# Conv-shaped attention, two layers on 8 cores: the last key block of chunks 2 and 3 summed by TensorE instead of being added, with new engine orders

## The chip, the cores and the metric

The kernel runs on all 8 cores of one Trainium2 chip. Every core runs the same program on one image of the batch of 8. The metric is device microseconds of the slowest core. Each core has TensorE (PE), VectorE (DVE), ScalarE (ACT), GpSimd (POOL) and SyncE (SP), which issues DMAs.

## The reference

Input is x of 8 x 256 x 32 x 32, so each core has 256 channels by 1024 positions. Layer 0 is a group norm, 8-head self-attention with 32 channels a head, an output projection and a residual. Layer 1 is one attention over all positions with 32-channel queries and keys and 256-channel values, scaled by gamma, and a residual.

```
h = groupnorm(x) * gn_w + gn_b
q, k, v = split(qkv_w @ h + qkv_b)             # 8 heads, 32 channels each
w = softmax((q * s)^T (k * s)), s = 32 ** -0.25   # 1024 x 1024 for each head
x = x + proj_w @ (v w^T) + proj_b
q, k, v = Wq @ x, Wk @ x, Wv @ x
x = gamma * (v softmax(q^T k)^T) + x
```

The softmax needs, for each query, the maximum over all keys, the exponentials, and the sum of the exponentials over all keys.

## The kernel before, in words

**Layer 0.** The 8 heads are two groups of 4, and the queries two halves of 512, which gives four *chunks* (group, half), numbered 0 to 3 in the code: (0,0), (1,0), (0,1), (1,1). The title's second and third chunk are 1 and 2. For each chunk and head:
- *Maxima.* A score tile with queries on the partitions (`M`, L631, 128 x 512) is made only so that VectorE can take its row maximum (L909). The maxima of a chunk are collected (`MC`, L1027), transposed on TensorE (`T`, L656), negated and split into two parts (L943, L945), and sent by SP (L508) into two extra rows of the stacked queries.
- *Scores.* A second tile with keys on the partitions (`S`, L544) has the maximum already taken off by those rows. ScalarE turns each half unit into exponentials (`E`, L756). A *unit* is one key block of 128 keys and one pair of heads, 1024 columns; its exponentials go to one of 13 buffers of `probs`. A buffer is free again once its unit has been multiplied and added.
- *Products.* For each key block, four matmuls of 32 output columns, one a head, multiply values by exponentials (`PV`, L556). Each float32 matmul appears as two records in the trace, so one step is 8 records.
- *Sums over keys.* The exponentials of the 8 key blocks are added elementwise into an accumulator `acc` of the head pair, by GpSimd (`A`, L860) or by VectorE (`A`, L1060). Then TensorE sums over the partitions with a small matrix `pick` (`SUM`, L571). Matmuls with `pick` may also take exponentials of a block directly from `probs`, into the same PSUM totals (`ST`, L571): 16 matmuls, 32 records. VectorE inverts the totals (L1041), TensorE spreads them over the channels (`SPREAD`, L644), and VectorE multiplies (L920).

The table `ADDER` says who adds each key block of each chunk: `P` GpSimd, `V` VectorE, `T` TensorE directly. Block 0 is read together with block 1 and needs no entry. After a query half comes the projection (`P`, L665, L951), then keys and queries (`QK1`, L671) and values (`VT1`, L678, L971) of layer 1.

**Layer 1** has one head and four chunks of 256 queries, with products split into high and low parts (L594), and row maxima by L912.

**What sets the order.** There is no scheduler at run time. Each engine has a few chains of steps (`M`, `S`, `V` for the products, `Z` for direct terms and sums, `U`, `F`, `X`, ...), and the strings in `TURNS` say, engine by engine, how many steps of which chain come next. `banks` gives the PSUM bank of every step that takes one, 8 banks in all. Semaphores enforce what depends on what: a step that takes a bank waits for the last reader of it, an exponential waits for the reuse of its `probs` buffer. Engines work through their own order and never overtake.

A direct term and the wait of the sum read:

```
def direct_term(ci, blk):
    wait_exp(pe, unit_no(ci, blk, 1))
    term = [probs[:, unit_no(ci, blk, pair) % PRING, :] for pair in range(2)]
    add_to_totals(ci, blk, term).then_inc(s_direct, 1)

def before(ci, blk):
    return max(b for b in range(blk) if ADDER[ci][b] != "T")
```

`sum_up` waits for the add of block `before(ci, 8)`; an exponential that reuses a buffer waits for the direct term if its old block was `T`, else for its add.

Of the kernel before, what the change touches and what calls it, by code (L numbers as in the profile page):

```python
# [31 lines left out]
C, T = 256, 1024  # L32
# [26 lines left out]
PRING = 13  # L59
HRING = 4  # L60
BANKS = 8
ADDER = ("-PPPPPPP","-PPPPPVV","-PPPPPVV","-PVVVVVT")
PIECES = 4
PIECE = HALF // PIECES
CONSTS = 9
# [2 lines left out]


TURNS = {  # L70
# [17 lines left out]
}  # L88

# [31 lines left out]
def unit(n):  # L121

    ci, i = n // UNITS, n % UNITS
    return (ci, i % SB, i // SB) if IN_PAIRS[ci] else (ci, i // 2, i % 2)
# [13 lines left out]
def adds(who):  # L138

    return [(ci, blk, pair) for ci, blk, pair in map(unit, range(L0_UNITS)) if ADDER[ci][blk] == who]  # L140

# [11 lines left out]
    "Z": [e for ci in range(len(CHUNKS))  # L153
          for e in [("ST", ci, blk) for blk in range(1, SB) if ADDER[ci][blk] == "T"] + [("SUM", ci)]],
    "U": [("SPREAD", ci) for ci in range(len(CHUNKS))] +
# [68 lines left out]
def attention(nc, x, qkv_wT, qkv_b, gn_w, gn_b, proj_wT, proj_b, wq3T, wk3T, wvT, gamma, ident_in, gavg_in, pick_in, onto_in, out):  # L224
# [19 lines left out]
    with ExitStack() as ctx:  # L244
# [163 lines left out]
        def wait_add(eng, ci, blk, pair):  # L408

            who = ADDER[ci][blk]  # L410
            if who == "P":
# [3 lines left out]
            else:  # L415
                eng.wait_ge(s_addd[ci, pair], 16 * ADDER[ci][:blk + 1].count("D"))

        def before(ci, blk):

            return max(b for b in range(blk) if ADDER[ci][b] != "T")  # L420

        def wait_added(eng, n):

            ci, blk, pair = unit(n)
            if ADDER[ci][max(blk, 1)] == "T":
                eng.wait_ge(s_direct, direct.index((ci, blk)) + 1)
# [716 lines left out]
```

## Time and profile before

| | us |
|---|---|
| median of 3 runs | 214.56 |
| lowest and highest | 212.65, 229.5 |
| profiled execution | 212.77 |
| its span on the slowest core | 211.0 |
| TensorE busy | 198.2 |
| VectorE busy | 169.1 |
| GpSimd busy | 127.7 |
| ScalarE busy | 109.6 |

The profile page is one execution on its slowest core. Its span runs from the first to the last instruction; the execution's own time is 1.77 us longer. A group row names line, engine, operation, output and inputs, count, busy time, mean ns of one, and the idle time ahead with what ended it. TensorE's busy time overlaps within itself, since the ends of matmuls are modelled; the distance from one start to the next says what a matmul costs in a row.

### The profile page before, as it was taken

The numbers are of one execution on the slowest core, as the hardware profiler recorded it, in microseconds if no ns is written. First come the engines' busy times: TensorE is split into PE (matmuls) and PEld (weight loads), VectorE is DVE, ScalarE is ACT, GpSimd is POOL, SyncE is SP. The second block draws the span as 40 slices with busy tenths as digits, with TensorE's granted clock in tenths as the row PEclk, the third lists the DMA queues.
The fourth block names the chain that finished last, engine by engine and source line by source line (L and its number), as shares of the span: only waits on it lengthen the run. The fifth ranks groups of instructions, "written<-read, shape, count | busy, mean of one in ns | idle before, by whom it ended". The sixth has DMA issues, their size and how long they took to land.

```text
span 211.0 us, 3430 instructions; the slowest of 8 cores (208.8 to 211.0 us)
## 1 busy us (share of the span) xinstructions
PE 198.2 (94%) x1235; PEld 131.7 (62%) x1235; DVE 169.1 (80%) x275; ACT 109.6 (52%) x207; POOL 127.7 (61%) x80
## 2 busy tenths in 40 slices
PE   8989859799999999999999999989999989999993
PEld 8884328656855355546445556455444668999993
DVE  1452598698999999996699877999995689999963
ACT  2053300785656149449478576587800446886420
POOL 8620730579999999999969999604000004779720
PEclk9969996999999999999999999999999999999999
DMA  6760692392243014000000000000000000001021
GB/s 133 230 191 13 139 233 66 69 220 86 54 103 73 0 46 100 12 0 6 0 0 0 6 0 0 2 5 0 3 0 0 0 3 0 0 3 51 0 99 53
DMA packets 8449, 10.56 MB, mean 50 GB/s; under 512 B 2864, under 2 KB 5168, under 8 KB 8432
## 3 DMA queue, kind: packets, MB, share of 16 engines
q1 hardware_dynamic: 6784, 7.38, 13.3%
q0 software_dynamic: 1072, 2.89, 5.8%
q8 instruction: 10, 0.16, 0.3%
q10 hardware_dynamic: 576, 0.07, 0.3%
q14 instruction: 7, 0.06, 0.1%
HBM read 2.92 MB, written 1.05 MB: 19 GB/s over the span
## 4 chain that ended last, share of the span: by engine, by line
PE 74%; DVE 11%; DMA 7%; ACT 4%; issue 2%; ACTq 1%; SPq 0%; DVEq 0%
PE psum L631 15%; PE psum L544 15%; PE psum L556 14%; PE psum L594 6%; PE psum L708 5%; DMA qkvb<-in_qkv_b 4%; PE psum L717 4%; DVE mpart L912 4%; PE psum L665 3%; DVE qs L1068 3%; DMA qs<-part_lo 3%; PE psum L571 2%; PE psum L522 2%; PE psum L644 2%; PE psum L671 2%
## 5 line engine op out<-in xcount | busy, mean ns | idle before, releaser
L756 ACT ACTIVATE probs<-psum 128x512 f32<-128x512 f32 x144 | 77.3, 609 | 36.4 <-PE psum L544 29.6
L909 DVE TENSOR_REDUCE mpart<-psum 128x1 f32<-128x512 f32 x128 | 79.1, 679 | 10.3 <-PE psum L631 10.3
L860 POOL TENSOR_TENSOR acc<-acc,probs 128x1024 f32<-128x1024 f32 x28 | 67.1, 2415 | 2.1 <-ACT probs L756 0.5
L631 PE MATMUL psum<-ks,qs 96*128 96x512 f32 x128 | 44.8, 427 | 3.4 <-DMA qs<-part_lo 1.2
L544 PE MATMUL psum<-qs,ks 98*128 98x512 f32 x128 | 45.2, 422 | 0.8 <-ACT probs L756 0.7
L631 PEld LDWEIGHTS psum<-ks,qs 96*128 96x128 f32 x128 | 23.3, 192 | 18.7 <-ACT probs L756 7.0
L544 PEld LDWEIGHTS psum<-qs,ks 98*128 98x128 f32 x128 | 22.7, 189 | 17.9 <-ACT probs L756 7.3
L556 PE MATMUL psum<-probs,vt 128*32 128x512 f32 x256 | 32.2, 599 | 0.0
L881 POOL TENSOR_TENSOR acc<-probs 128x1024 f32<-128x1024 f32 x4 | 10.0, 2489 | 34.2 <-ACT ks L758 34.2
L860 POOL TENSOR_TENSOR acc<-probs 128x1024 f32<-128x1024 f32 x8 | 19.9, 2503 | 12.8 <-ACT probs L756 12.8
L1060 DVE TENSOR_TENSOR acc<-acc,probs 128x1024 f32<-128x1024 f32 x18 | 24.6, 1385 | 0.7
L594 PE MATMUL psum<-ks 128*128 128x256 f32 x64 | 18.8, 294 | 0.2 <-issue 0.2
L594 PE MATMUL psum<-qs,ks 128*128 128x256 f32 x64 | 18.1, 282 | 0.0
L594 PE MATMUL psum<-ks,qs 128*128 128x256 f32 x64 | 18.0, 282 | 0.0
L522 PE MATMUL psum<-probs 128*128 128x128 f32 x80 | 13.4, 343 | 1.3 <-POOL probs L841 1.0
L708 PE MATMUL psum<-h,wqkv 128*128 128x512 f32 x32 | 14.5, 594 | 0.0
L1068 DVE TENSOR_TENSOR qs<-probs,ks 128x512 fp32r<-128x512 f32 x16 | 14.2, 929 | 0.0
L522 PEld LDWEIGHTS psum<-probs 128*128 128x128 f32 x80 | 12.8, 255 | 1.5 <-POOL probs L841 1.0
L556 PEld LDWEIGHTS psum<-probs,vt 128*32 128x32 f32 x256 | 6.5, 109 | 11.3 <-issue 8.8
L594 PEld LDWEIGHTS psum<-ks 128*128 128x128 f32 x64 | 12.2, 190 | 0.6 <-ACT ks L758 0.6
L594 PEld LDWEIGHTS psum<-qs,ks 128*128 128x128 f32 x64 | 12.2, 191 | 0.1
L594 PEld LDWEIGHTS psum<-ks,qs 128*128 128x128 f32 x64 | 12.2, 190 | 0.0
(100 smaller groups left out, 231.4 us busy)
## 6 DMA issues: line engine op xcount, KB each, us to landing
y<-in_x SPq DMA_DIRECT2D x4, 256.0 KB, 5.4
qs<-part_hi SPq DMA_DIRECT2D x16, 64.0 KB, 2.0
qs<-part_lo SPq DMA_DIRECT2D x16, 64.0 KB, 2.0
ks<-attn POOLq DMA_DIRECT2D x8, 128.0 KB, 4.3
qs<-attn SPq DMA_DIRECT2D x16, 64.0 KB, 2.0
ks<-part_lo POOLq DMA_DIRECT2D x7, 128.0 KB, 4.3
ks<-part_hi POOLq DMA_DIRECT2D x6, 128.0 KB, 4.6
out<-attn SPq DMA_DIRECT2D x3, 256.0 KB, 2.2
```

What stands on the lines that cost most here:

```text
L522: mm(psum[:, BANKS - 1, 0:P], ones, ones, start=True, stop=True)
L544: mm(dst, ks[g][0:ROWS, j, blk * P:(blk + 1) * P], qs[g][0:ROWS, c, j, :], start=True, stop=True).then_inc(s_st, 1)
L556: last = mm(pv[CH * j:CH * (j + 1), :], vt[:, blk, g * P + CH * j:g * P + CH * (j + 1)], probs[:, unit_no(ci, blk, j // 2) % PRING, (j % 2 ...
L594: last = mm(dst, v[:, blk, m * P:(m + 1) * P], p, start=(opens and blk == 0 and v is vt1_hi and p is hi), stop=(blk == SB - 1 and v is vt1 ...
L631: last = mm(dst, qs[g][0:STACK, c, j, tb * P:(tb + 1) * P], ks[g][0:STACK, j, half * HALF:(half + 1) * HALF], start=True, stop=True)
L708: last = mm(dst, wqkv[:, k, col:col + P], h[:, k, n * HALF:(n + 1) * HALF], start=(k == 0), stop=(k == KT - 1))
L756: last = nc.scalar.activation(probs[:, n % PRING, part], src, ACT.Exp)
L860: pool.tensor_tensor(a, first, probs[:, n % PRING, :], ALU.add).then_inc(s_addp, 1)
L881: pool.tensor_tensor(*dst, src, ALU.add).then_inc(s_add1, 1)
L909: last = dve.reduce_max(mpart[:, TB * j + tb, half:half + 1], filled_bank, AX.X)
L1060: dve.tensor_tensor(a, first, probs[:, n % PRING, :], ALU.add).then_inc(s_addv, 1)
L1068: dve.tensor_tensor(probs_lo[:, i % HRING, part], probs[:, n % PRING, part], probs_hi[:, i % HRING, part].bitcast(F32), ALU.subtract).then ...
```

## The change

In `ADDER`, block 7 of chunks 1 and 2 turns from `V` to `T`: VectorE no longer adds its exponentials, and TensorE takes them directly into the totals. The orders of all engines but GpSimd, and the bank table, are new. The functions are untouched. Of the tables a line or two stand here.

```diff
-ADDER = ("-PPPPPPP","-PPPPPVV","-PPPPPVV","-PVVVVVT")
+ADDER = ("-PPPPPPP","-PPPPPVT","-PPPPPVT","-PVVVVVT")
...
-    "scalar": ("F6 X F X E11 X E2 F E3 X E3 F E30 C E19 C E7 R E36 C E3 D E7 W E7 C D W2 E2 W E6 R C E6 R E C E "
-               "R C R2 "),
+    "scalar": ("F7 E X E5 X E7 F E2 X E X E14 F E17 C E26 C E36 R E4 W E15 C D C D W2 E2 W E6 R E4 C E2 C E R E "
+               "C R3 "),
...
-    "sync": ("Q6 T2 Q2 T Q6 T Q4 T3 O5 "),
+    "sync": ("Q5 T Q2 T Q2 T Q5 T Q4 T3 O5 "),
```

ScalarE at the start of the exponentials, before (L802 copies values, L798 makes the high parts, L756 is the exponential):

```order
12 L798 ACTIVATE attn<-psum,qkbs 128x512 x2
13 L802 COPY vt<-psum 128x4x128
14 L798 ACTIVATE attn<-psum,qkbs 128x512
15 L802 COPY vt<-psum 128x4x128
16 L756 ACT_TABLE_LOAD
17 L756 ACTIVATE probs<-psum 128x512 x11
```

and now:

```order
12 L798 ACTIVATE attn<-psum,qkbs 128x512 x3
13 L756 ACT_TABLE_LOAD
14 L756 ACTIVATE probs<-psum 128x512
15 L802 COPY vt<-psum 128x4x128
16 L756 ACTIVATE probs<-psum 128x512 x5
17 L802 COPY vt<-psum 128x4x128
```

The table load and the first exponential now stand ahead of both value copies.

TensorE around the sum of chunk 1 (L571 with `acc` is the sum, with `probs` the direct term; L556 the products), before:

```order
137 L556 MATMUL psum<-probs,vt 32x512 x4
138 L544 MATMUL psum<-qs,ks 128x512 x4
139 L631 MATMUL psum<-ks,qs 128x512
140 L571 MATMUL psum<-acc,pick 32x128 x16
141 L556 MATMUL psum<-probs,vt 32x512 x4
142 L656 MATMUL psum<-ident,mcol 8x128
```

and now:

```order
138 L556 MATMUL psum<-probs,vt 32x512 x12
139 L571 MATMUL psum<-probs,pick 32x128 x16
140 L656 MATMUL psum<-ident,mcol 8x128
141 L571 MATMUL psum<-acc,pick 32x128 x16
142 L544 MATMUL psum<-qs,ks 128x512 x3
```

The direct term stands behind a run of three product steps, with the sum close behind. Over the whole order the 32-column work stands in 21 runs before and in 13 now.

VectorE at the end of layer 0, before (L1060 adds, L1041 inverts the totals):

```order
66 L1060 TENSOR_TENSOR acc<-acc,probs 128x1024
67 L951 SCALAR_TENSOR_TENSOR y<-psum,outb,y 128x512
68 L943 TENSOR_SCALAR mrow<-psum 8x128
69 L945 SCALAR_TENSOR_TENSOR mrow<-psum,mrow 8x128
70 L1060 TENSOR_TENSOR acc<-acc,probs 128x1024 x6
71 L963 TENSOR_TENSOR ks<-psum,ks 32x512
72 L966 TENSOR_TENSOR qs<-psum,qs 32x512
73 L1041 RECIPROCAL recs<-psum 128x128
74 L1060 TENSOR_TENSOR acc<-acc,probs 128x1024 x7
```

and now:

```order
63 L1060 TENSOR_TENSOR acc<-acc,probs 128x1024 x5
64 L971 TENSOR_TENSOR qs<-psum,ks 128x512
65 L1041 RECIPROCAL recs<-psum 128x128
66 L1060 TENSOR_TENSOR acc<-acc,probs 128x1024 x7
67 L920 TENSOR_TENSOR attn<-attn,psum 128x512
68 L1041 RECIPROCAL recs<-psum 128x128
69 L963 TENSOR_TENSOR ks<-psum,ks 32x512
70 L966 TENSOR_TENSOR qs<-psum,qs 32x512
```

There are two adds fewer here, and the remainders of layer 1's keys and queries (L963, L966) stand behind all adds instead of between them.

## Rows read from the trace of the kernel before

**Rows 1.** The page, busy time, share of the span, instructions of each engine.
```profile
PE 198.2 (94%) x1235; PEld 131.7 (62%) x1235; DVE 169.1 (80%) x275; ACT 109.6 (52%) x207; POOL 127.7 (61%) x80
```

**Rows 2.** Busy time by stretch: length, then PE, PEld, DVE, ACT, POOL, clock, DMA.
```profile
41.80:95.70 53.90, 53.78 (x301) 30.68 (x302) 50.76 (x87) 30.76 (x59) 50.52 (x27) 1.00 0.29 70
95.70:132.50 36.80, 36.80 (x223) 20.10 (x222) 29.49 (x47) 26.39 (x52) 34.63 (x15) 1.00 0.01 2
132.50:158.00 25.50, 24.44 (x227) 12.83 (x225) 24.52 (x25) 15.50 (x30) 5.04 (x3) 1.00 0.01 2
171.60:190.70 19.10, 18.81 (x138) 17.49 (x138) 18.70 (x33) 13.86 (x28) 11.10 (x7) 1.00 0.01 2
```

**Rows 3.** Timeline of TensorE: start, length, engine, line, operation, count, idle time ahead.
```profile
68.26 1.92 PE L556 MATMUL psum<-probs,vt 128*32 128x512 f32 x16
70.12 0.74 PE L631 MATMUL psum<-ks,qs 96*128 96x512 f32 x2
...
96.23 1.07 PE L556 MATMUL psum<-probs,vt 128*32 128x512 f32 x8
97.23 0.50 PE L544 MATMUL psum<-qs,ks 98*128 98x512 f32 x1
97.57 0.40 PE L631 MATMUL psum<-ks,qs 96*128 96x512 f32 x1
97.81 0.40 PE L544 MATMUL psum<-qs,ks 98*128 98x512 f32 x1
...
105.94 0.39 PE L631 MATMUL psum<-ks,qs 96*128 96x512 f32 x1
106.26 1.06 PE L556 MATMUL psum<-probs,vt 128*32 128x512 f32 x8
...
153.14 1.06 PE L571 MATMUL psum<-probs,pick 128*32 128x128 f32 x32
154.02 1.90 PE L556 MATMUL psum<-probs,vt 128*32 128x512 f32 x16
```

**Rows 4.** VectorE: its largest group from 41.8 to 95.7, and timeline rows.
```profile
L909 DVE TENSOR_REDUCE mpart<-psum 128x1 f32<-128x512 f32 x78 | 47.5, 678 | 2.4 <-PE psum L631 2.4
...
42.36 8.46 DVE L909 TENSOR_REDUCE mpart<-psum 128x1 f32<-128x512 f32 x14 [1.19 <-PE psum L631]
51.79 0.28 DVE L943 TENSOR_SCALAR mrow<-psum 8x128 fp32r<-8x128 f32 x1 [0.76 <-PE psum L656]
73.51 0.28 DVE L943 TENSOR_SCALAR mrow<-psum 16x128 fp32r<-16x128 f32 x1 [0.45 <-PE psum L656]
```

**Rows 5.** Timeline at the start of the exponentials.
```profile
34.19 2.80 PE L717 MATMUL psum<-wqkv,h 128*128 128x128 f32 x16
39.08 0.27 PE L656 MATMUL psum<-ident,mcol 128*4 128x128 f32 x1
39.88 1.28 ACT L756 ACT_TABLE_LOAD   x1
41.83 0.98 PE L631 MATMUL psum<-ks,qs 96*128 96x512 f32 x3 [1.06 <-ACT probs L756]
```

**Rows 6.** Adds: durations min/median/max of all on VectorE, then one on each engine.
```profile
L1060 DVE TENSOR_TENSOR acc<-acc,probs x18: 1162/1226/3586, 104.9 to 154.7; 128x1024 f32<-128x1024 f32 x18
...
132.65 3.59 DVE L1060 TENSOR_TENSOR acc<-acc,probs 128x1024 f32<-128x1024 f32 x1
132.78 2.37 POOL L860 TENSOR_TENSOR acc<-probs 128x1024 f32<-128x1024 f32 x1
```

**Rows 7.** Timeline: last maximum of chunk 2, last projection, start of layer 1.
```profile
94.97 0.69 DVE L909 TENSOR_REDUCE mpart<-psum 128x1 f32<-128x512 f32 x1 [0.43 <-PE psum L631]
163.11 0.75 DVE L951 SCALAR_TENSOR_TENSOR y<-psum,outb,y 128x512 f32<-128x512 f32 x1 [0.96 <-PE psum L665]
164.01 1.93 PE L671 MATMUL psum<-y,wqk 128*96 128x512 f32 x4 [0.94 <-DVE y L951]
170.56 0.43 DVE L933 CAST mrow<-psum 2x256 fp32r<-2x256 f32 x1 [0.58 <-PE psum L660]
```

26 rows, old and new, of the table TURNS are left out of this document.

## The prediction, made before the changed kernel had run

> **What bounds the kernel now.** I read the page's busy shares first, then the busy time by stretch, then the timelines of TensorE and VectorE. TensorE is busy 94% of the span and VectorE 80% [rows 1]. That average hides a change of pace-setter [rows 2]. From 41.8 to 95.7 us both engines are full: VectorE works 50.76 of 53.9 us, nearly all on the 78 row maxima of L909. From 95.7 to 132.5 TensorE has no idle time at all while VectorE is idle for 7.3 us. From 132.5 to 158 both are above 95%. So four VectorE additions, which is what the change takes away, are worth something only where VectorE is late, and 32-column matmuls, which it adds, cost their full time from 95.7 on.
>
> **What it removes and adds.** "Add" below is one VectorE addition of 1024 columns. Four go (block 7 of chunks 1 and 2, two head pairs each): 4 x 1.226 = 4.9 us of VectorE by the median [rows 6]. Two fall among maxima between 105 and 115 us, where VectorE has idle time, so they are worth nothing there; the other two stand in the pile that ends the first layer. In their place TensorE gets two direct terms. From the start of the present one to the next step is 154.02 - 153.14 = 0.88 us [rows 3], so +1.76 us of TensorE.
>
> **Runs of product steps.** The new order also groups the 32-column work (products L556, sums L571) into fewer runs. One step alone takes 97.23 - 96.23 = 1.00 us, two take 70.12 - 68.26 = 1.86, so a further step costs 0.86 and the run itself 0.14. The score matmul behind a run reaches its successor after 0.34, where 97.81 - 97.57 = 0.24 is the spacing in a row, so 0.10 more; the one ahead of a run takes 106.26 - 105.94 = 0.32, so 0.09 more [rows 3]. A run costs 0.14 if only the first part is real, 0.33 if all three are. Counted in the two orders, 21 runs become 13, with the term of chunk 2 as a run of its own. Eight fewer give -1.1 to -2.6 us. I take 0.33: the pattern repeats at each run. The Trainium skill (TensorEngine Tiling (Array Packing), "Key Properties") says that changing the tiling mode drains the TensorE. By that rule a direct term placed alone pays the drain as well as its 0.88 us, and the count of runs matters more than the count of steps; the rows agree in that a run costs more than its steps.
>
> **The VectorE-paced part, to 95.7 us.** Neither order has an add here, so only order counts.
> - Start. Today ScalarE copies the second value block, then loads its table (1.28 us) and only then takes the first exponential; TensorE waits 1.06 us for a bank and VectorE 1.19 us for a maximum [rows 4, 5]. The new ScalarE order puts the first exponential, and with it the table, ahead of both value copies, and SP sends the first row of maxima (L508) ahead of three query copies it stood behind. The wait should go: -1.2. From 34.19 to the transposition at 39.08 TensorE now needs 4.9 us; in the new order the same stretch is 1.72 (two projections), three score matmuls at 0.24 and one value block of 1.8, so 4.2. Up to another 0.6; I take 0.3. Together -1.5, bounds 0 and -1.8.
> - Projection remainders. VectorE is idle 0.76 and 0.45 us behind the maxima of a chunk, until the transposed maxima are there [rows 4]. The new order puts a 0.7 us remainder (L955) into each gap. At most -0.7 and -0.45; I take -0.9 in all, bounds 0 and -1.15. The maxima reach the query rows later by up to 0.7 us; the next chunk's first scores are eight or more steps off, which hides it.
> - Longer runs. Two runs of three product steps (2 x 0.86 + 1.00 = 2.7 us plus the edges, 3.0) now stand in this part. VectorE can live on the four or five maxima issued ahead (0.61 us each, 47.5/78), some 2 to 3 us less what it has already eaten. I take 0.9 lost in the two, bounds 0 and 2.0.
>
> Sum up to 95.7: -1.5 (bounds -2.95 and +2.0).
>
> **The TensorE-paced part, 94.7 to 163.1 us** (from the last maximum of chunk 2 to the end of the last output projection) [rows 7]. Counted in the orders, today it holds 110 score-type matmuls, 24 product or sum steps and 13 runs; the new one 105, 28 and 8. The rest is the same work. The difference is -5 x 0.235 (two scores done earlier, three maxima moved behind the projection) + 0.86 (a product step moved in) + 3 x 0.88 (the two direct terms and the first sum, moved in) - 5 x 0.33 = -1.2 + 0.9 + 2.6 - 1.65 = +0.7 us. With a run at 0.14 it is +1.7. So this part is longer, unless waits go. Between 132.5 and 158 TensorE is idle 25.5 - 24.44 = 1.06 us [rows 2]; its waits there are for exponentials, whose buffers are freed by adds, and for the last add. Two adds of 1.226 fewer in that pile, and exponentials that no longer need them before they may reuse a `probs` buffer, should take most of it: -1.0. Bounds: 0, and -2.8 if waits that hide under modelled matmul ends go too.
>
> **The add that takes 3.59 us.** One add ran from 132.65, and GpSimd's add from 132.78 for 2.37; 1.226 + 2.37 = 3.6 [rows 6]. So an add can lose a whole GpSimd add. The Trainium skill (SBUF — State Buffer, "SBUF: two separate sides") calls the port pair that the two share an exclusive lock held for the whole instruction; this trace agrees. In the new order GpSimd should be through its additions for chunk 2 and the first of chunk 3 by the time the adds start. That frees VectorE for 2.4 us, but ahead of the sum of chunk 2, where TensorE comes later anyway, so I count nothing.
>
> **Behind the projection.** Three maxima matmuls (0.7 us) now follow it. TensorE waits 0.94 us there for VectorE [rows 7], which covers them; their 2.4 us on VectorE end as the casts that it waits for are ready. A value remainder (L971) now fills the 0.58 us gap before the first transposed maximum: up to -0.6. From 171.6 to 190.7 nothing is removed. I count 0, bounds -0.6 and +0.5.
>
> **Sum.** -1.5 + 0.7 - 1.0 + 0 = -1.8 us. The profiled execution took 212.77 us (span 211.0 and 1.77 around it), so 211.0 us. The median of the three runs is 214.56, 1.8 above that execution; I forecast against the profiled one.
>
> **Rivals.**
> 1. *All small gains come (18%).* Start, gaps and waits at their good ends, long runs hidden: -2.95 + 0.7 - 2.8 = -5.0, with 0.5 given back in the last stage: 208.2 us. For it: both engines are so full that each hole costs. Against: eight small terms would have to go one way.
> 2. *Nothing comes of it (20%).* The early gain is real but TensorE, full from 95.7 on, has 0.7 to 1.7 us more to do, and the waits it had move elsewhere: -1.5 + 1.7 = 212.9. For it: the zero idle time in [rows 2].
> 3. *Long runs starve VectorE (12%): slower.* In the VectorE-paced part the runs of three steps, with the transposition behind one of them, leave VectorE dry. No gain at the start, +2.0 there, +0.7 behind, no wait gone: 215.5 us. With the +0.7 and the -1.0 of the forecast it is slower than before once VectorE's idle time up to the last maximum of chunk 2 is over 0.3 us above today's 3.1 us; without the -1.0, at once. For it: VectorE was full with runs of one and two steps.
> The forecast itself, 209.7 to 212.4, has 50%.
>
> **Range and chances.** The range runs from 208.0 (rival 1's value, just inside) to 215.2, which leaves out the outer part of rivals 1 and 3. About 2% (4.3 us) is what a measurement of this kernel can tell from no change. Faster by over 2% means below 208.5: half or more of rival 1, 13%. Slower by over 2% means above 217: the tail of rival 3, and a stall that I don't see, 5%. Within 2%: 82%.
>
> **What would show it.** The first exponential should start near 38 us, not 41.2, and the last maximum of chunk 2 near 93.5, not 95.0. There should be 64 more L571 matmul records (32 for each term), each term some 0.9 us. VectorE's adds should number 14. The idle times of 0.76 and 0.45 behind the chunk maxima should be gone. TensorE should be nearly free of idle time from 95 to 160, and the last projection should end near 161.3. I am wrong if VectorE's idle time up to 95 grows, if TensorE waits for banks in the last ten adds, or if the second layer (158 to 211) changes by over a microsecond.

## The result, and the profile after

The changed kernel took **220.07 us** (median of four runs, 219.5 to 220.98). The kernel before took 212.65 and 214.56 in the two executions that the ratio uses; the ratio is 1.031, 95% interval [1.021, 1.041]: slower. The forecast was 211.0 with a range up to 215.2. Executions in which half of the chip ran at a lower clock, which come with either kernel, are left out of all ratios, and where too few others were left, no ratio is given.

The page of the changed kernel: the busy shares, the granted clock in 40 slices, and the group of VectorE's adds.

```profile
PE 196.2 (90%) x1299; PEld 136.4 (63%) x1299; DVE 172.3 (79%) x271; ACT 108.8 (50%) x207; POOL 126.4 (58%) x80
PEclk9999997999999999999995599999999999999999
L1060 DVE TENSOR_TENSOR acc<-acc,probs 128x1024 f32<-128x1024 f32 x14 | 30.1, 2164 | 0.7
```

Against [rows 1], TensorE has 64 records more, as the two terms want, and is less busy. The 14 adds of VectorE cost 30.1 us, where 14 at the 1.226 us of [rows 6] would cost 17.2. TensorE's granted clock is at half for two slices.

The adds of chunk 1 in the timeline of the slowest core: VectorE's first, GpSimd's (POOL), then TensorE's.

```profile
104.44 13.44 DVE L1060 TENSOR_TENSOR acc<-acc,probs 128x1024 f32<-128x1024 f32 x1
...
98.15 7.07 POOL L860 TENSOR_TENSOR acc<-acc,probs 128x1024 f32<-128x1024 f32 x3
105.19 4.71 POOL L860 TENSOR_TENSOR acc<-probs 128x1024 f32<-128x1024 f32 x2
109.86 6.93 POOL L860 TENSOR_TENSOR acc<-acc,probs 128x1024 f32<-128x1024 f32 x3
125.40 11.73 POOL L860 TENSOR_TENSOR acc<-acc,probs 128x1024 f32<-128x1024 f32 x5 [8.62 <-ACT probs L756]
...
118.62 1.93 PE L571 MATMUL psum<-probs,pick 128*32 128x128 f32 x32 [8.89 <-DVE mpart L909]
121.15 0.37 PE L656 MATMUL psum<-ident,mcol 128*8 128x128 f32 x1 [0.60 <-DVE mcol L1027]
121.45 1.94 PE L571 MATMUL psum<-acc,pick 128*32 128x128 f32 x32
```

One add of VectorE takes 13.44 us. An add that waits for GpSimd shows as busy in the trace, so its start is the time at which it asks: here 104.44, while GpSimd adds without a pause. TensorE meanwhile waits 8.9 us ahead of the direct term. GpSimd's additions end near 105.2, 107.5, 109.9, 112.2 and 114.5, and VectorE gets in at none of these ends. It gets in when the row stops, at 116.79: 116.79 + 1.2 is within 0.1 us of 104.44 + 13.44. By then VectorE has issued no maximum, TensorE has no bank to write scores to, ScalarE has no scores to exponentiate, and GpSimd runs out of exponentials: the row ends because it has starved the engine that feeds it. All eight cores show it (13.4 to 13.7 us).

The kernel before asked at the same place. Its first add of chunk 1 began while GpSimd's row was about to stop. GpSimd's rows there:

```profile
98.17 7.05 POOL L860 TENSOR_TENSOR acc<-acc,probs 128x1024 f32<-128x1024 f32 x3
107.39 5.71 POOL L860 TENSOR_TENSOR acc<-probs 128x1024 f32<-128x1024 f32 x2 [2.17 <-ACT probs L756]
```

GpSimd stood still for 2.17 us, from 105.2 to 107.4, waiting for the exponentials of chunk 2. In the new order it has nothing to wait for there, and the pause is gone.

The granted clock around the stall (columns as in [rows 2]):

```profile
112.00:116.00 4.00, 0.00 (x0) 0.00 (x0) 4.00 (x1) 0.00 (x0) 4.00 (x3) 0.77 0.00 0
116.00:120.00 4.00, 1.38 (x28) 1.41 (x32) 4.00 (x4) 0.00 (x0) 0.79 (x1) 0.50 0.00 0
120.00:124.00 4.00, 3.40 (x47) 2.15 (x40) 2.07 (x6) 0.00 (x0) 0.00 (x0) 0.50 0.03 7
```

The clock fell to 0.50, the lower level of 1.2 GHz, at about 114.6, while TensorE still stood idle, and rose again at about 124.2. So the first 5.6 us of TensorE's new work, from 118.6 on, ran at 0.50. A term took 1.93 us there, against 1.06 in [rows 3].

What was forecast for the stretches before and behind (VectorE, then ScalarE):

```profile
51.11 0.75 DVE L955 SCALAR_TENSOR_TENSOR part_lo<-psum,qkbs,part_hi 128x512 fp32r<-128x512 f32 x1
51.78 0.27 DVE L943 TENSOR_SCALAR mrow<-psum 8x128 fp32r<-8x128 f32 x1
93.32 0.63 DVE L909 TENSOR_REDUCE mpart<-psum 128x1 f32<-128x512 f32 x1
93.98 0.19 DVE L1027 TENSOR_REDUCE mcol<-mpart 128x16 f32<-128x32 f32 x1
170.08 0.75 DVE L951 SCALAR_TENSOR_TENSOR y<-psum,outb,y 128x512 f32<-128x512 f32 x1 [0.96 <-PE psum L665]
...
38.03 1.28 ACT L756 ACT_TABLE_LOAD   x1
39.33 0.60 ACT L756 ACTIVATE probs<-psum 128x512 f32<-128x512 f32 x1
```

The table load with the first exponential, and the last maximum of chunk 2, came 1.85 and 1.65 us earlier than in [rows 5, 7]; the first gap of [rows 4] is filled. The last projection is 7.0 us later than in [rows 7]. So the early part gained at least what was forecast, and everything lost was lost between 95 and 170.

### The profile page after: what moved, and what is told of

Same layout as the page of the kernel before. It is cut to its first block, busy times and chain, and to the rows that moved or that the text cites. A ratio compares the mean times of both kernels' runs of the same rounds, so it can differ in the third digit from the quotient of the medians.

```text
span 217.7 us, 3550 instructions; the slowest of 8 cores (213.5 to 217.7 us)
## 1 busy us (share of the span) xinstructions
PE 196.2 (90%) x1299; PEld 136.4 (63%) x1299; DVE 172.3 (79%) x271; ACT 108.8 (50%) x207; POOL 126.4 (58%) x80
## 3 DMA queue, kind: packets, MB, share of 16 engines
HBM read 2.92 MB, written 1.05 MB: 18 GB/s over the span
## 4 chain that ended last, share of the span: by engine, by line
PE 73%; DMA 9%; DVE 7%; issue 6%; ACT 2%; SPq 1%; DVEq 0%
PE psum L544 14%; PE psum L631 12%; PE psum L556 11%; PE psum L594 11%; PE psum L708 6%; DMA wqkv<-in_qkv_wT 4%; PE psum L665 3%; PE psum L571 3%; DMA qs<-part_lo 3%; PE psum L717 2%; PE psum L534 2%; PE psum L644 2%; PE psum L671 2%; DVE mpart L909 2%; PE psum L678 2%
## 5 line engine op out<-in xcount | busy, mean ns | idle before, releaser
L756 ACT ACTIVATE probs<-psum 128x512 f32<-128x512 f32 x144 | 77.0, 614 | 52.3 <-PE psum L544 44.7
L860 POOL TENSOR_TENSOR acc<-acc,probs 128x1024 f32<-128x1024 f32 x28 | 66.0, 2377 | 10.7 <-ACT probs L756 9.1
L631 PEld LDWEIGHTS psum<-ks,qs 96*128 96x128 f32 x128 | 24.2, 195 | 13.2 <-DVE mpart L909 3.1
L544 PEld LDWEIGHTS psum<-qs,ks 98*128 98x128 f32 x128 | 24.1, 192 | 13.0 <-issue 4.4
L1060 DVE TENSOR_TENSOR acc<-acc,probs 128x1024 f32<-128x1024 f32 x14 | 30.1, 2164 | 0.7
L556 PE MATMUL psum<-probs,vt 128*32 128x512 f32 x256 | 30.3, 596 | 0.0
L881 POOL TENSOR_TENSOR acc<-probs 128x1024 f32<-128x1024 f32 x4 | 9.8, 2452 | 34.1 <-ACT ks L758 34.1
L860 POOL TENSOR_TENSOR acc<-probs 128x1024 f32<-128x1024 f32 x8 | 19.0, 2380 | 12.3 <-ACT probs L756 12.3
L594 PE MATMUL psum<-ks 128*128 128x256 f32 x64 | 18.8, 294 | 0.2 <-issue 0.2
L556 PEld LDWEIGHTS psum<-probs,vt 128*32 128x32 f32 x256 | 7.2, 109 | 13.8 <-issue 10.7
L1068 DVE TENSOR_TENSOR qs<-probs,ks 128x512 fp32r<-128x512 f32 x16 | 13.6, 877 | 0.1
L522 PE MATMUL psum<-probs 128*128 128x128 f32 x80 | 11.8, 313 | 1.0 <-POOL probs L841 1.0
L594 PEld LDWEIGHTS psum<-ks 128*128 128x128 f32 x64 | 12.2, 190 | 0.5 <-issue 0.5
L594 PEld LDWEIGHTS psum<-qs,ks 128*128 128x128 f32 x64 | 12.2, 191 | 0.1
L571 PE MATMUL psum<-probs,pick 128*32 128x128 f32 x96 | 4.1, 323 | 8.9 <-DVE mpart L909 8.9
```

The lines of the kernel that those rows point to most:

```text
L522: mm(psum[:, BANKS - 1, 0:P], ones, ones, start=True, stop=True)
L544: mm(dst, ks[g][0:ROWS, j, blk * P:(blk + 1) * P], qs[g][0:ROWS, c, j, :], start=True, stop=True).then_inc(s_st, 1)
L556: last = mm(pv[CH * j:CH * (j + 1), :], vt[:, blk, g * P + CH * j:g * P + CH * (j + 1)], probs[:, unit_no(ci, blk, j // 2) % PRING, (j % 2 ...
L571: last = mm(totals[CH * j:CH * (j + 1), 0:PIECE], pick[:, q, :], term[j // 2][:, col:col + PIECE], start=(opens and q == 0), stop=(blk == ...
L594: last = mm(dst, v[:, blk, m * P:(m + 1) * P], p, start=(opens and blk == 0 and v is vt1_hi and p is hi), stop=(blk == SB - 1 and v is vt1 ...
L631: last = mm(dst, qs[g][0:STACK, c, j, tb * P:(tb + 1) * P], ks[g][0:STACK, j, half * HALF:(half + 1) * HALF], start=True, stop=True)
```

## The experiments

Theory 1 through all of them: VectorE's add is held out by GpSimd's row, and a pause in the row ends it. Rivals: the long runs of product steps starve VectorE, or the direct terms themselves cost more.

**GpSimd stands back once.** Its addition A(2,1,0), the one at 105.19, waits until VectorE has made both adds of A(1,6).

```diff
 def own_add(ci, blk, pair):
+    if (ci, blk, pair) == (2, 1, 0):
+        pool.wait_ge(s_addv, adds("V").index((1, 6, 1)) + 1)
```

> The changed kernel, with one wait more: GpSimd waits for both VectorE adds of key block 6 of chunk 1 before it begins its additions for chunk 2. Theory 1 (a VectorE add that asks while GpSimd's additions follow each other without a wait gets its turn only when that row of additions ends): the 13.4 us add falls to 1.2 to 3.6 us, TensorE's wait of 8.9 us at the direct term and the half clock behind it go, and the kernel gains 8 to 10 us on the changed one, to 0.98 to 1.00 of the kernel before. Theory 2 (the add waits on something in the new order, such as a buffer or the products, and is only shown as busy): the add stays near 13 us and the time stays at about 1.03. Theory 3 (the lower clock comes first and slows the rest): the half clock stays in the records from about 112 us on.

Two executions took 209.91 and 210.39 us. The same kernel again:

> The kernel with GpSimd's wait ahead of its additions for chunk 2 once more, since too few of its runs could be compared. Theory 1: 0.985 to 0.995 of the kernel before, from 209.91 and 210.39 us against 212.05 for the fastest of before.

Ratio 0.987 [0.982, 0.992], median 210.58: with one wait more, the changed kernel beats the one before. The second run's timeline on core 2, VectorE then GpSimd:

```profile
100.36 2.02 DVE L1062 TENSOR_TENSOR acc<-acc,probs 128x1024 f32<-128x1024 f32 x1
127.41 11.16 DVE L1062 TENSOR_TENSOR acc<-acc,probs 128x1024 f32<-128x1024 f32 x5
...
104.84 4.72 POOL L862 TENSOR_TENSOR acc<-probs 128x1024 f32<-128x1024 f32 x2 [3.55 <-ACT probs L756]
109.52 18.73 POOL L862 TENSOR_TENSOR acc<-acc,probs 128x1024 f32<-128x1024 f32 x8
128.21 2.35 POOL L862 TENSOR_TENSOR acc<-probs 128x1024 f32<-128x1024 f32 x1
134.45 3.03 POOL L862 TENSOR_TENSOR acc<-probs 128x1024 f32<-128x1024 f32 x1 [3.89 <-ACT probs L756]
```

The add that took 13.44 takes 2.02, and the granted clock is 1.00 from 100 to 136 us, so Theories 2 and 3 fall. But the five adds of chunk 2 take 11.16 in place of some 6: asked at 127.41, in the tenth addition of a row of eleven that began at 104.84, VectorE loses the end at 128.2 and gets in when the row stops at 130.56; the add of [rows 6] lost an end at the same place. TensorE stands idle from 137.6 to 139.2, and its clock falls at about 139.3 on that core:

```profile
136.00:140.00 4.00, 2.29 (x11) 0.89 (x5) 4.00 (x4) 2.06 (x4) 1.49 (x1) 0.92 0.00 0
140.00:144.00 4.00, 3.91 (x7) 1.95 (x7) 3.79 (x5) 1.70 (x3) 0.00 (x0) 0.50 0.00 0
```

**The wait two additions later**, at A(2,2,0), so that the row goes on for two additions behind VectorE's request.

> As the run before, but GpSimd's wait stands two additions later, ahead of key block 2 of chunk 2. Theory 1: the long add ends when the two additions of key block 1 have ended, so it takes about two GpSimd additions more than in the run before, 6 to 7 us instead of 13.4, TensorE waits 2 to 4 us, and the kernel is 5 to 8 us faster than the changed one. A lock that is passed on after each GpSimd addition would give an add of at most 3.6 us here. Theory 2: 13 us again.

One execution took 213.24 us, and no ratio is given. Core 1, with its clock at 1.00 throughout the stretch, then the clock on core 0:

```profile
101.12 6.53 DVE L1062 TENSOR_TENSOR acc<-acc,probs 128x1024 f32<-128x1024 f32 x1
...
101.86 4.70 POOL L862 TENSOR_TENSOR acc<-probs 128x1024 f32<-128x1024 f32 x2
110.11 11.72 POOL L862 TENSOR_TENSOR acc<-acc,probs 128x1024 f32<-128x1024 f32 x5 [3.55 <-DVE acc L1062]
...
112.00:116.00 4.00, 4.00 (x27) 2.95 (x20) 1.65 (x2) 2.15 (x5) 4.00 (x3) 0.50 0.01 2
```

6.53 = 106.56 - 101.12 + 1.1: VectorE gets in when the row stops, here after two additions; the add takes 6.5 to 6.8 us on all eight cores. Behind it TensorE's clock fell to 0.50 on seven of them, core 0 among them, and stayed at 1.00 on core 1 alone.

**The two halves of the change.** First the terms alone: the orders of before, two terms in TensorE's (each `Z` that is followed by the sum becomes `Z2`), four adds out. Then the new orders alone, with block 7 added by VectorE and no terms.

```diff
-ADDER = ("-PPPPPPP","-PPPPPVV","-PPPPPVV","-PVVVVVT")
+ADDER = ("-PPPPPPP","-PPPPPVT","-PPPPPVT","-PVVVVVT")
```

> The orders of the kernel before, with the two direct terms put just ahead of their sums and the four adds left out, nothing else moved. Theory 1: GpSimd has its gap of 2.2 us at 105 us as before, the two adds of chunk 1 fall into it and take 1.2 us each, no long add, clock at full. TensorE has 1.8 us more and VectorE 4.9 less, so 0.99 to 1.01 of the kernel before. If instead the direct terms themselves cause the stall, a long add or a TensorE wait of several us appears and it is 1.02 or more.

> The new orders of the changed kernel with key block 7 of chunks 1 and 2 added by VectorE as before (the four adds stand right behind those of block 6), without the two direct terms. Theory 1: the order brings the adds into GpSimd's row of additions, so the first add of chunk 1 again takes 12 us or more, and the kernel is 1.03 to 1.05 of the kernel before. If the direct terms cause it, the long add is gone and the time is 0.99 to 1.01.

Terms alone: ratio 1.004 [1.000, 1.009], no change. Orders alone: 1.066 [1.058, 1.074], worse than the 1.03 to 1.05 expected: without a direct term to do, TensorE stands idle for 13.6 us there, against 8.9 + 0.6. Terms alone first, orders alone behind:

```profile
106.05 2.62 DVE L1060 TENSOR_TENSOR acc<-acc,probs 128x1024 f32<-128x1024 f32 x2
108.49 4.78 POOL L860 TENSOR_TENSOR acc<-probs 128x1024 f32<-128x1024 f32 x2 [2.04 <-ACT probs L756]
...
104.20 13.32 DVE L1059 TENSOR_TENSOR acc<-acc,probs 128x1024 f32<-128x1024 f32 x1
104.82 4.73 POOL L859 TENSOR_TENSOR acc<-probs 128x1024 f32<-128x1024 f32 x2
```

The pause of 2.04 us is there with the old orders and gone with the new, and the lockout goes with it. The terms and the adds left out are no cause; the order is.

**The start alone**, in the kernel before: the new order up to the exponentials, nothing else.

> The kernel before with only the start reordered as in the changed one: the first value block and its copy earlier, the last key projection later, the first exponential and its table ahead of both value copies, and the first row of maxima sent ahead of three query copies. All adds by VectorE as before. The prediction put 1.5 us on this: the last maximum of chunk 2 at 93.5 and the time at 0.993. If the early gain is taken up again in the part that TensorE paces, the last maximum is earlier and the time the same (0.998 to 1.002). If the adds at 105 us lose their gap in GpSimd's row, a long add appears and it is slower.

Ratio 0.995 [0.991, 0.999], about -1.1 us: the start term of the forecast (-1.5) comes, most of it. From the start of VectorE's first maximum to the end of chunk 2's last it takes 67.9 to 68.9 us on the eight cores, against 69.4 to 70.6 before.

**A second wait of GpSimd**, as in the first experiment, before A(3,1,0) too.

> As that one, and GpSimd also waits for VectorE's adds of block 6 of chunk 2 before its first addition for chunk 3. In the run with one wait the five adds there took 11.26 us instead of 6.1, asked for 0.9 us before GpSimd ended its second last addition, with one more right behind. Theory 1: the first add of the five takes up to 2.4 us less and the run about 8.5 instead of 11. TensorE is what ends last there, since VectorE waits 2.0 us for the sum of chunk 3, so the time gains at most 1 us on the kernel with one wait: 0.98 to 0.995 of the kernel before. If VectorE set the end of layer 0, it would gain 2.4.

Ratio 0.991 [0.987, 0.995], no better than one. VectorE's adds became 3.08 for two and 5.87 for three, but between them it now waited 2.6 us for GpSimd, which had been made late.

**The lock by itself.** A program of its own, with rows of GpSimd additions and an add of VectorE asked for behind the first of each.

> The lock by itself; this kernel computes nothing of the reference and copies x to the output. On every core GpSimd runs rows of 128x1024 additions in SBUF, and VectorE asks for one such addition (1.2 us alone) behind the first of the row, after 0 to 3 filler maxima from PSUM of 0.6 us. Stages in order: rows of 6 with 0, 1, 2, 3 fillers; of 3 and of 9 with 1; of 6 in which each addition waits for the last one; four rows of 6 whose next addition is made ready by ScalarE about 1.8, 0.8, 0.8 and 0.4 us ahead of the end of the running one (fillers 1, 1, 2, 1); last, 8 additions of VectorE in a row with one of GpSimd in between. Theory 1 (held to the end of the row): the add takes about 1.2 us and the rest of the row, so about 13, 12.4, 11.8, 11.2 us in the first four stages, 5.3 with a row of 3, 19.5 with a row of 9. Rival (passed on at each end): never over 3.6 us, whatever the length. From the kernel before, where adds of 1.38 and 1.61 us stood between GpSimd additions that ScalarE had made ready late, theory 1 expects the last two or three paced rows to let VectorE in at 3.6 us or less. In the last stage, as the run of seven adds with 1.1 us more shows, GpSimd's addition gets in at the next end and takes at most 3.6 us.

My theory in its first form, that a row is always held to its end, fell. In every one of these stages VectorE got in at the next end, after 1.2 to 3.3 us. The other way round the next end is enough too. Here VectorE has the row, and GpSimd puts one addition in:

```profile
170.30 12.06 DVE L115 TENSOR_TENSOR vec_acc<-vec_acc,vec_src 128x1024 f32<-128x1024 f32 x8 [9.21 <-POOL pool_acc L82]
172.86 3.38 POOL L82 TENSOR_TENSOR pool_acc<-pool_acc,pool_src 128x1024 f32<-128x1024 f32 x1 [2.65 <-DVE vec_acc L115]
```

Eight adds alone would be 9.8 us; the addition of GpSimd, 2.33, is inside the 12.06.

**Is it the age of the row?**

> A program of its own that copies x to the output and computes nothing of the reference. Twelve stages, each a row of 12 GpSimd additions (fp32, 128 x 1024, some 2.33 us each) that begins after a pause; VectorE asks for one such addition (1.2 us alone) only after 1, 2, 4, 6 or 8 additions of the row have ended, with variants at 8: none or two other operations ahead of it, each GpSimd addition waiting for the one just before it (own), a second wait long met (two), ScalarE writing SBUF all along (act), a short pause of GpSimd before its seventh addition (gap), and in the last stage 26 maxima of VectorE during the row ahead of its addition. Theory A (the row's age decides: the longer GpSimd has run without a pause, the less it lets go): asked after 1 or 2 additions VectorE's addition takes 1.3 to 3.3 us as in the micro program before; asked after 6 or 8 it takes what is left of the row, 8 to 14 us; own and gap bring it back to 2 to 3 us; act, two and the maxima change nothing. Theory B (the age is nothing, something else of the real kernel holds VectorE out): every stage gives 1.2 to 3.3 us, with the possible exception of act, two or the one with maxima, and whichever of them gives 8 us or more names the cause.

No. Asked behind 1, 2, 4, 6 or 8 additions VectorE needed 2.0 to 3.3 us, in all variants. The stage with 8 (VectorE, GpSimd):

```profile
146.50 2.73 DVE L107 TENSOR_TENSOR vec_acc<-vec_acc,vec_src 128x1024 f32<-128x1024 f32 x1
127.44 28.57 POOL L79 TENSOR_TENSOR pool_acc<-pool_acc,pool_src 128x1024 f32<-128x1024 f32 x12 [1.53 <-DVE top L111]
```

**Is it the other engines' traffic?**

> A program of its own that copies x to the output and computes nothing of the reference. Twelve rows of 12 GpSimd additions as in the micro program before, where VectorE's addition got in at the next end at every age of the row (2.66 to 3.34 us). Now work of the other engines runs beside the row, alone and together: ScalarE reading PSUM and writing SBUF, TensorE multiplying fp32 tiles out of SBUF, DMA copies within SBUF, and eight sources in turn, one of them shared with VectorE. Theory C (other engines' traffic pulls the parts of GpSimd apart, so that one always has the port): the stages with all of it give 8 us or more when asked after 8 additions, less when asked after 2, 2 to 3 us with the wait for the own last addition, and the row's additions stand 2.34 us or more apart in place of 2.30; one of the single stages shows which traffic does it. Theory D (traffic is nothing; in the real kernel the order of its waits or what precedes the addition holds it out): 2.6 to 3.4 us in every stage.

2.0 to 2.9 us in every stage. So rows of this kind are not enough, nor with that traffic beside them. (The copies by DMA ran on long behind the rows; the program's 634 us are theirs.) GpSimd's additions stood 2.30 us apart in these programs, against 18.78 / 8 = 2.35 in the changed kernel: what slows them in the real kernel wasn't reproduced.

**GpSimd waits for itself.** Every addition of GpSimd alternates between two accumulators, so it waits for the one before the last. It is now also made to wait for the last.

```diff
 def own_add(ci, blk, pair):
+    own = adds("P").index((ci, blk, pair))
+    if own:
+        pool.wait_ge(s_addp, own)
```

> The changed kernel with one wait more: each of GpSimd's additions of blocks waits until its own last addition has ended, in place of only the one before the last. Nothing else changes. Theory A (GpSimd's parts drift apart over a long row in which each may start the next addition before the others have ended the last, and then one of them always holds the port; a wait for its own last addition brings them together each time): the addition of 13.44 us at 104.44 becomes 2 to 3.6 us, the five at the end of chunk 2 take under 9 us, GpSimd's additions stand 2.4 to 2.5 us apart in place of 2.35, the granted clock stays near 1 between 116 and 124 us, and the time is 210 to 213 us, ratio 0.98 to 1.0. Theory B (VectorE is held out by something else in this kernel): the addition still takes 11 to 14 us, the clock falls to 0.50, and the time is 219 to 222 us, ratio 1.025 to 1.04.

> The kernel of the run before, once more, since the kernel before came out at 217.57 us there, with most of its runs disturbed, and no ratio could be formed. 210 to 214 us, ratio 0.98 to 0.995: the two halves of chunk 1's and chunk 2's adds come in between GpSimd's at 1.2 us each, and the rest of the change comes through as in the kernel where GpSimd stands back once (0.987).

Ratio 0.992 [0.984, 0.999] in the second run. The first run's core 5, GpSimd and VectorE:

```profile
86.62 21.10 POOL L863 TENSOR_TENSOR acc<-acc,probs 128x1024 f32<-128x1024 f32 x8
104.25 1.23 DVE L1063 TENSOR_TENSOR acc<-acc,probs 128x1024 f32<-128x1024 f32 x1 [0.39 <-POOL acc L863]
```

The lockout is gone though GpSimd never waits for VectorE; in the second run VectorE asked in the middle of an addition on four cores and got in after 2.8 to 3.2 us. But the row of eight takes 21.1 us (with one add of VectorE in it) in place of 18.8, and the ratio stays above that of the single waits below.

**One such wait, at three places.** At A(2,1,0), right behind VectorE's request; at A(1,5,0), two additions ahead of the end at which VectorE could get in; at A(1,3,0), six ahead. The changed kernel itself ran beside them, on the same chip.

```diff
 def own_add(ci, blk, pair):
+    if (ci, blk, pair) == (1, 5, 0):
+        pool.wait_ge(s_addp, adds("P").index((1, 5, 0)))
```

> The changed kernel with one wait: GpSimd's addition A(2,1,0), the one that started at 105.19, right behind VectorE's request at 104.44, waits for the one just before it. Theories C and F both expect VectorE in: 1.9 to 2.1 us in place of 13.44, time 211 to 215 us. If even so it stays out for 11 to 14 us, what let it in with a wait at every addition was that its request came in the pause itself (it started there on the end of GpSimd's addition), not the meeting of GpSimd's parts.

> The changed kernel with one wait: GpSimd's addition A(1,5,0), which started at 100.50 in the changed kernel, waits for the one just before it. VectorE's addition asks some 4 us later, in the middle of the next addition of GpSimd, with no pause of GpSimd at hand. Theory C (the parts of GpSimd drift apart over a long row, and one meeting puts them together for some additions): VectorE's addition takes 1.9 to 3.3 us in place of 13.44, the clock stays near 1, time 211 to 215 us. Theory F (without a pause exactly behind the request VectorE never gets in here): it takes 11 to 14 us and the time is 218 to 222 us.

> The changed kernel unchanged, on the chip of the other three of this call. If VectorE's addition at 104 takes 13.4 us here too and the ratio is near 1.03, the short additions in the kernels with a single wait come from the wait and not from the chip they ran on. If it takes 2 to 3 us here, the lockout is a matter of the chip, and nothing follows from the single waits.

> The changed kernel with GpSimd's addition A(2,1,0) waiting for the one just before it, now timed against the kernel before: its one time was 206.49, beside a before of 216.9. VectorE's addition takes 1.2 to 2.1 us, the five at the end of chunk 2 take 7.2 us (the request comes just behind an end of GpSimd's addition, so that it loses none) in place of 11.2 in the kernel where GpSimd stands back once. That is 4 us less in front of the last sums: ratio 0.965 to 0.985, 207 to 211 us. If those 4 us are hidden beside TensorE: 0.985 to 0.99.

> The same with the wait at A(1,5,0), two additions earlier. VectorE's addition takes 1.9 to 2.3 us with no pause of GpSimd behind the request, the five 7.4 us, ratio 0.965 to 0.99, the same as the kernel with the late wait to within 0.01.

> The same with the wait at A(1,3,0), four additions earlier still, so that some five additions without a meeting stand between it and VectorE's request. Theory C (the parts drift apart again with each addition): locked out again, 11 to 14 us, time 217 to 222 us, or let in after one or two lost ends, 4.5 to 7 us, if the drift takes that long; 2 to 3.3 us if one meeting lasts for more than five additions. Whichever it is, it is the number of additions that a meeting is good for in this kernel.

| kernel | time, us | ratio | first add |
|---|---|---|---|
| changed, again | 219.3, 219.6 | 1.029 [1.024, 1.034] | 13.3 to 13.6 |
| wait at A(2,1,0) | 206.5; again 207.6, 207.7 | none | 1.2 to 2.1 |
| wait at A(1,5,0) | 207.4; again 204.9, 207.1, 208.0 | 0.969 [0.960, 0.979] | 1.8 to 2.3 |
| wait at A(1,3,0) | 223.9, with two cores at a lower clock | none | 13.5 to 13.9 on six cores |

The adds in detail, core 2 of each: changed again, wait at A(2,1,0), at A(1,5,0), at A(1,3,0).

```profile
103.97 13.44 DVE L1060 TENSOR_TENSOR acc<-acc,probs 128x1024 f32<-128x1024 f32 x1
...
104.59 1.87 DVE L1062 TENSOR_TENSOR acc<-acc,probs 128x1024 f32<-128x1024 f32 x1
...
82.58 18.97 POOL L862 TENSOR_TENSOR acc<-acc,probs 128x1024 f32<-128x1024 f32 x8
101.52 6.67 POOL L862 TENSOR_TENSOR acc<-probs 128x1024 f32<-128x1024 f32 x2
100.37 2.26 DVE L1062 TENSOR_TENSOR acc<-acc,probs 128x1024 f32<-128x1024 f32 x1
127.83 7.40 DVE L1062 TENSOR_TENSOR acc<-acc,probs 128x1024 f32<-128x1024 f32 x5
...
82.41 19.00 POOL L862 TENSOR_TENSOR acc<-acc,probs 128x1024 f32<-128x1024 f32 x8
101.38 4.71 POOL L862 TENSOR_TENSOR acc<-probs 128x1024 f32<-128x1024 f32 x2
100.22 13.84 DVE L1062 TENSOR_TENSOR acc<-acc,probs 128x1024 f32<-128x1024 f32 x1
```

With the wait at A(1,5,0) there is no pause behind the request: the row of 8 ends at 101.55, and VectorE is in between it and the next (100.37 + 2.26 = 101.55 + 1.1). Two additions have passed since the wait. The five adds of chunk 2 take 7.40 there, in place of the 11.16 where GpSimd stands back once: they ask at 127.83, within GpSimd's last addition of the row (126.83 to 129.22), so there is no end to lose. With the same wait four additions earlier VectorE stays out, but for cores 6 and 7. Their granted clock was lower (0.81 on core 6 from 60 to 112 us), so the exponentials came late and GpSimd waited for them just ahead of VectorE's request; this is core 6:

```profile
109.01 5.69 POOL L862 TENSOR_TENSOR acc<-probs 128x1024 f32<-128x1024 f32 x2 [2.46 <-ACT probs L756]
111.00 1.46 DVE L1062 TENSOR_TENSOR acc<-acc,probs 128x1024 f32<-128x1024 f32 x1
```

**What is shown and what is not.** Shown in this kernel, with one added wait each and the changed kernel timed on the same chip: VectorE gets in at an end of GpSimd's additions if GpSimd pauses or waits for its own last addition at that end, or did so one or two additions before, and not if six or more have passed since. What a pause or such a wait sets right inside GpSimd is inference. The Trainium skill (GPSIMD Engine Reference, "2.1 Instruction dispatch") says that each of GpSimd's eight cores starts its share of the next instruction when its share of the last is done, and that completion holds back only what waits on the instruction's semaphore. By that rule the cores can drift apart along a row until one of them always has the port, and the traces fit: a wait for the own last addition lets VectorE in, and wears off. No run here shows the cores apart. What stays open is why the rows of the programs of their own, up to 12 additions long and with each addition waiting for the one before the last as here, never locked VectorE out. So the order is shown to be the cause in this kernel, and how GpSimd keeps VectorE out is not.

The kernel with the wait at A(1,5,0) beats both kernels, at 0.969 on three executions.

## Why the prediction was wrong, point by point

**The step that failed** is the term for the add that takes 3.59 us: "So an add can lose a whole GpSimd add", and "I count nothing". The lock was there in [rows 6], 3.59 = 1.226 + 2.37, and I read one lost addition as the most that it could cost, at one place. In fact VectorE had lost one end of a row that happened to stop at the next. I never laid GpSimd's row beside the two adds of chunk 1 that stayed, at 104: it would have shown that they were safe by a pause of 2.17 us, which the new order removes. One of them took 13.44 us, and TensorE stood idle for 8.9. The forecast had no term for it; rival 3 had another mechanism (starving by long runs) and 215.5 us, and only the 5% for "a stall that I don't see" covered the outcome. That the two adds taken away from among the maxima are worth nothing was right: the terms alone give 1.004. That GpSimd "should be through" by the time the adds of chunk 2 start was not: where nothing stalls before, GpSimd was still at work, and they took 7.40 to 11.2 us.

What the lockout cost can be read between the end of the last maximum of chunk 2 and the last projection, on the slowest core of each. Before it is 163.11 - 95.70 = 67.4 us [rows 2, 7]. After it is 170.08 - 93.98 = 76.1. With one wait at A(1,5,0), core 4:

```profile
94.34 0.19 DVE L1029 TENSOR_REDUCE mcol<-mpart 128x16 f32<-128x32 f32 x1
158.57 0.75 DVE L953 SCALAR_TENSOR_TENSOR y<-psum,outb,y 128x512 f32<-128x512 f32 x1 [0.97 <-PE psum L665]
```

that is 64.2. (Over all cores: 67.4 to 67.5, 75.3 to 80.4, and 64.0 to 64.5.) So the lockout costs 11.9 us: 8.9 + 0.6 of TensorE standing idle, and most of the rest the half clock behind it (a term and a sum at 1.93 in place of 1.06 are 1.7). The ratios say the same: 1.029 with, 0.969 without.

**The TensorE-paced part, +0.7 - 1.0,** was mis-sized as well. Without the lockout it is 64.2 - 67.4 = -3.2 us, not -0.3. The miss hid behind the larger one. I counted steps by their place in the order, from the score matmul of the last maximum on, but took times from the end of that maximum on VectorE. These are the score matmuls, in the kernel before and in the one with the wait at A(1,5,0):

```profile
94.53 0.40 PE L631 MATMUL psum<-ks,qs 96*128 96x512 f32 x1
...
91.24 0.42 PE L631 MATMUL psum<-ks,qs 96*128 96x512 f32 x1
```

The maximum ends 1.2 us behind the matmul before (95.70), and 3.1 us behind it in the new order (94.34), where the sum and most of three product steps are done by then. That is 1.9 of the 3.2 us. By the bounds of the count the part went from 163.11 - 94.53 = 68.6 to 158.57 - 91.24 = 67.3, so -1.25 in place of -0.3. The waits of TensorE in the part, 1.0 us, are gone as forecast; the +0.7 for steps and runs came out near -0.2, and no run here says which of its terms was too high.

**The VectorE-paced part, -1.5,** looks as if it held, as the end of the last maximum moved from 95.70 to 93.98, -1.7. But these are times from the start of the span on the slowest cores. From the start of VectorE's first maximum to the end of chunk 2's last it was 69.4 to 70.0 us on six cores before, and 65.4 to 66.1 on seven cores of the changed kernel: about -4. The slowest core of each is one whose granted clock was between 0.5 and 0.65 from 32 to 36 us; there it went from 70.6 to 68.7, -1.9. So the agreement is luck, and the term too small. The start brought -1.3 of it (the kernel with the start alone). The rest came with the other new orders, where I had -0.9 for the gaps and +0.9 for the long runs; which of them was wrong is not shown. One gap of 0.88 us in the maxima is new, but it stands behind a run of two product steps (80.33 to 82.18), not behind one of three.

**Terms, records, adds:** 64 records and 14 adds, as said. The terms alone are worth nothing (1.004), so 4.9 us less of VectorE bought no more than the 1.8 us that TensorE had to do in their place.

**The tail, 0,** held: from the last projection to the end of the span it is 47.9 us before, 47.6 after.

Rival 3 fell with the kernels in which GpSimd stands back or waits: the long runs are all there, and the ratios are 0.969 to 0.992. Rival 1, all gains coming, gave 208.2; freed of the lockout the change gives 205 to 208.

## What to carry to other kernels

When an order moves work of VectorE with two SBUF inputs, lay GpSimd's row beside it: if GpSimd adds there without a pause, the operation may be held out until the row stops, and the stop may come only when the stall has starved GpSimd. A single wait of GpSimd for its own last instruction, at the place or two instructions ahead of it, removed this here, at a price of 0.2 us (18.97 for a row of 18.78), where the same wait at every instruction gave part of it back. When counting steps of a stretch from an order, bound the stretch by events of the same engine, since TensorE may have issued what lies behind the bound several microseconds earlier.

## What the runs showed of the hardware that I had not expected

- The long wait was seen one way only. VectorE stayed out over five ends of GpSimd's additions, 12.2 us. GpSimd, asking while VectorE added, got in at the next end each time: 3.38 us in the program of its own (where VectorE got in at the next end as well), and 3.03 us within the five adds where GpSimd stands back once. The Trainium skill (SBUF — State Buffer, "SBUF: two separate sides") has whichever starts first hold the ports for its whole instruction; that fits each single wait of 1.9 to 3.6 us here. The 13.44 us goes over five more instructions of GpSimd, which the hold of one does not explain.
- The granted clock fell to 0.50 within 8.9 us of idle TensorE in the changed kernel, and at the end of 1.7 us of it on one core where GpSimd stands back once, so an add held out can cost more than its own wait. Behind the adds of 6.5 to 6.8 us it fell on seven cores and stayed at 1.00 on one.
